# Regrouping K inside the core: sixteen DMA transfers per step against identity products on TensorE

### Which function is being tuned?

```python
# modulated_linear: per batch b, w_mod = w * style, scaled by demod
def modulated_linear(x, s, aff_w, aff_b, w, b):
    style = s @ aff_w.T + aff_b
    w_mod = w[None] * style[:, None, :]
    demod = rsqrt(sum(w_mod * w_mod, axis=2) + 1e-8)
    return einsum('bni,boi->bno', x, w_mod * demod[:, :, None]) + b
# first layer (B = 64, N = 128 tokens, F = 512, 16 heads of D = 32)
kx = modulated_linear(x, s, k_...).reshape(B, N, 16, 32)
q = k = v = kx                       # attention among the 16 heads of one token
A = softmax(einsum('bnhd,bnjd->bnhj', q, k) / sqrt(32))
x = x + modulated_linear(einsum('bnhj,bnjd->bnhd', A, v).reshape(B, N, F), s, o_...)
# second layer, of rank K = 30
U = (cond @ W_dec + b_dec).reshape(B, 513, 30)
param = einsum('bik,kj->bij', U, V)
x = x + einsum('bsd,bde->bse', x, param[:, :-1]) + param[:, -1][:, None]
```

### What was edited?

TensorE multiplies each 32-partition group of kn by a 32x32 block of the identity into the four banks of Gp, in the midst of the O projection, whose tiles are cut up around it. ScalarE copies two of these banks into kp, VectorE the other two, and the first layer's four tiles follow on VectorE without a break. kn, kq, aq and an change their layouts, so that each transfer of the result moves whole rows of 512 elements. The four placing transfers are shared by SyncE's and GpSimd's queues. The copies of the step's result (yb) go from ScalarE to VectorE, and the order of hi, x and lo at the start of the step changes. The first step's K is still moved by transfers.

```diff
-        kn_v = kn.rearrange("p (m q n) -> p m q n", m=KT, q=Q)
+        kn_v = kn.rearrange("p (q m n) -> p m q n", m=KT, q=Q)
-        an_v = an.rearrange("p (m q n) -> p m q n", m=KT, q=Q)
+        an_v = an.rearrange("p (q m n) -> p m q n", m=KT, q=Q)
+        def group(a, part, col):
+            return a[D * part:D * (part + 1), TOK * col:TOK * (col + 1)]
+        def kp_group(k):
+            return kp[:, :, :, :].rearrange("p g c (k m n) -> p k m (g c) n", k=4, n=2)[:, k]
+        def regrouped(k):
+            return g_bank(k).rearrange("p (m a n) -> p m a n", m=KT, n=2)
 # SyncE
-                if nxt:
-                    sp.wait_ge(act_k, 4 * (t + 2))
-                    sp.wait_ge(dve_kp, t + 1)
-                    for k in range(4 - GD):
-                        for q in range(Q):
-                            sp.dma_start(kq_s[D * q:D * (q + 1), :, k, :], kn_v[D * k:D * (k + 1), :, q, :])\
-                              .then_inc(k_moved, 16)
...
-                    for q in range(Q):
+                    sp.wait_ge(act_kp, 2 * (t + 1))
+                    for q in range(2):
                         p = slice(32 * q, 32 * (q + 1))
                         sp.dma_start(bds[p, q, :], kp[p, :, :, :].rearrange("p g c e -> p (g c e)"))\
...
-                        sp.dma_start(an_v[D * k:D * (k + 1), :, q, :], aq_s[D * q:D * (q + 1), :, k, :])\
-                          .then_inc(a_moved, 16)
+                        sp.dma_start(group(an, k, q), group(aq, q, k)).then_inc(a_moved, 16)
 # TensorE
+                def regroup_k():
+                    pe.wait_ge(act_k, 4 * (t + 2))
+                    pe.wait_ge(dve_sub, 4 * (t + 1))
+                    for k in range(4):
+                        p = slice(D * k, D * (k + 1))
+                        for q in range(Q):
+                            last = pe.matmul(g_bank(k)[D * q:D * (q + 1), :], ident[p, p], group(kn, k, q),
+                                             start=True, stop=True)
+                        last.then_inc(pe_kq, 1)
...
-                    for tiles in ((0, 1), (2,), (3,)):
-                        project(1, tiles, w_bank, pe_o, bank_free, part_ready)
+                    for i in range(3):
+                        o_part(0, i)
+                        o_part(1, i)
+                    for i in range(3):
+                        o_part(2, i)
+                    if nxt:
+                        regroup_k()
+                    for m in range(3):
+                        o_part(m, 3)
+                    for i in range(KT):
+                        o_part(3, i)
                 if cur:
                     pe.wait_ge(act_v, 4 * (t + 1))
+                    if nxt:
+                        pe.wait_ge(act_kp, 2 * (t + 1))
+                        pe.wait_ge(dve_kp, t + 2)
 # ScalarE
                 def x_with_bias(i):
-                    act.wait_ge(dve_lo, 4 * (t + 1) + i + 1)
+                    if i >= 2:
+                        act.wait_ge(dve_lo, 4 * (t + 1) + i + 1)
...
-                        if i == 2:
-                            x_with_bias(0)
-                    for i in range(1, KT):
-                        x_with_bias(i)
+                        if i < 2:
+                            x_with_bias(i)
+                    x_with_bias(2)
+                    x_with_bias(3)
...
-                    for i in range(KT):
+                    for i in range(3):
                         attended_hi(i)
                 if nxt:
                     k_out(2)
                     k_out(3)
+                if prev:
+                    attended_hi(3)
...
-                        act.wait_ge(k_moved, 64 * (4 - GD) * (t + 1))
-                        act.wait_ge(k_moved_pool, 64 * GD * (t + 1))
+                        for k in range(2):
+                            act.wait_ge(pe_kq, 4 * t + k + 1)
+                            act.activation(kp_group(k), regrouped(k), ACT.Copy).then_inc(act_kp, 1)
...
-                        act.activation(yb_v[:, b, :], g_bank(b), ACT.Copy).then_inc(act_y, 1)
 # VectorE
                 def styled_lo(i):
+                    if i < 2:
+                        dve.wait_ge(act_xtb, 4 * (t + 1) + i + 1)
                     dve.wait_ge(act_hi, 4 * (t + 1) + i + 1)
...
-                if cur:
-                    row_maxima(0)
                 if nxt:
                     styled_lo(3)
                 if cur:
+                    row_maxima(0)
...
-                if prev:
-                    first_layer(0)
-                    first_layer(1)
                 if nxt:
-                    dve.wait_ge(k_moved, 64 * (4 - GD) * (t + 1))
-                    dve.wait_ge(k_moved_pool, 64 * GD * (t + 1))
-                    dve.tensor_copy(kp[:, :, :, :].rearrange("p g c (h n) -> p h (g c) n", n=2), kq_v).then_inc(dve_kp, 1)
+                    for k in range(2, 4):
+                        dve.wait_ge(pe_kq, 4 * t + k + 1)
+                        last = dve.tensor_copy(kp_group(k), regrouped(k))
+                    last.then_inc(dve_kp, 1)
                 if prev:
-                    first_layer(2)
-                    first_layer(3)
+                    for m in range(KT):
+                        first_layer(m)
...
+                    for b in range(Q):
+                        dve.wait_ge(pe_y, 4 * (t - 1) + b + 1)
+                        dve.tensor_copy(yb_v[:, b, :], g_bank(b)).then_inc(dve_y, 1)
```

More of the change, by code:

```diff
@@ L58, in cond_resid_kernel @@
     E = 2 * H
-    GD = 2
-    GA = 8
+    AS = 8
     DQ = 2
@@ L102, in cond_resid_kernel @@
         bd_probs = p_diag.rearrange("p (c g q e) -> p c g q e", c=Q, g=GG, q=Q)
-        kn_v = kn.rearrange("p (m q n) -> p m q n", m=KT, q=Q)
+        kn_v = kn.rearrange("p (q m n) -> p m q n", m=KT, q=Q)
         kq_v = kq.rearrange("p (h c n) -> p h c n", h=H, n=2)
-        kq_s = kq.rearrange("p (m k n) -> p m k n", m=KT, k=4)
         v_v = vt.rearrange("p (g q d) -> p g q d", g=GG, q=Q)
         aq_v = aq.rearrange("p (h c n) -> p h c n", h=H, n=2)
-        aq_s = aq.rearrange("p (m k n) -> p m k n", m=KT, k=4)
-        an_v = an.rearrange("p (m q n) -> p m q n", m=KT, q=Q)
+        an_v = an.rearrange("p (q m n) -> p m q n", m=KT, q=Q)
         yb_v = yb.rearrange("p (q f) -> p q f", q=Q)
@@ L202, in cond_resid_kernel @@
         k0_moved, cleared_p = sem("k0_moved"), sem("cleared_p")
-        k_moved, k_moved_pool = sem("k_moved"), sem("k_moved_pool")
-        k_placed = sem("k_placed")
+        pe_kq, act_kp = sem("pe_kq"), sem("act_kp")
+        k_placed, k_placed_pool = sem("k_placed"), sem("k_placed_pool")
         a_moved, a_moved_pool = sem("a_moved"), sem("a_moved_pool")
@@ L210, in cond_resid_kernel @@
         pe_hilo = sem("pe_hilo")
-        act_hi, act_xtb, act_k, act_v, act_exp, act_aq, act_ahi, act_z, act_y, act_bp = (
-            sem(n) for n in ("act_hi", "act_xtb", "act_k", "act_v", "act_exp", "act_aq", "act_ahi", "act_z", "act_y", "act_bp"))
+        act_hi, act_xtb, act_k, act_v, act_exp, act_aq, act_ahi, act_z, act_bp = (
+            sem(n) for n in ("act_hi", "act_xtb", "act_k", "act_v", "act_exp", "act_aq", "act_ahi", "act_z", "act_bp"))
         dve_sub, dve_rsum, dve_inv, dve_prob, dve_turned = (
             sem(n) for n in ("dve_sub", "dve_rsum", "dve_inv", "dve_prob", "dve_turned"))
-        dve_lo, dve_max, dve_bp, dve_bs, dve_alo, dve_x1, dve_kp = (
-            sem(n) for n in ("dve_lo", "dve_max", "dve_bp", "dve_bs", "dve_alo", "dve_x1", "dve_kp"))
+        dve_lo, dve_max, dve_bp, dve_bs, dve_alo, dve_x1, dve_kp, dve_y = (
+            sem(n) for n in ("dve_lo", "dve_max", "dve_bp", "dve_bs", "dve_alo", "dve_x1", "dve_kp", "dve_y"))
         def steps(eng, body):
@@ L308, in body @@
                         sp.wait_ge(dve_alo, 4 * t)
-                    for n in range(16 - GA):
+                    for n in range(AS):
                         k, q = n // Q, n % Q
-                        sp.dma_start(an_v[D * k:D * (k + 1), :, q, :], aq_s[D * q:D * (q + 1), :, k, :])\
-                          .then_inc(a_moved, 16)
+                        sp.dma_start(group(an, k, q), group(aq, q, k)).then_inc(a_moved, 16)
                     if prev:
@@ L318, in body @@
                     for b in range(Q):
-                        sp.wait_ge(act_y, 4 * (t - 1) + b + 1)
+                        sp.wait_ge(dve_y, 4 * (t - 1) + b + 1)
                         sp.dma_start(out[Q * (t - 1) + b], yb_v[:, b, :]).then_inc(stored[b], 16)
@@ L352, in _ @@
                 for q in range(Q):
-                    pool.dma_start(kq_s[D * q:D * (q + 1), :, k, :], kn_v[D * k:D * (k + 1), :, q, :])\
-                        .then_inc(k0_moved, 16)
+                    pool.dma_start(group(kq, q, k), group(kn, k, q)).then_inc(k0_moved, 16)
             pool.wait_ge(pe_u, 2 * CH)
@@ L360, in body @@
                 if nxt:
[L362 to L367, removed]
+                    pool.wait_ge(pe_s, 4 * (t + 1))
```

(88 more changed lines are left out.)

### What does the profiler show before the change?

The page is one execution under the profiler, slowest core; times in us unless marked ns, Lnnn a source line. Parts: engine busy times, 40 slices in busy tenths (PEclk is TensorE's granted clock), DMA queues, the critical chain, the costliest instruction groups (busy, mean ns, idle before and its releaser), DMA issues.

```text
span 774.2 us, 19118 instructions
## 1 busy us (share of the span) xinstructions
PE 682.3 (88%) x7582; PEld 563.9 (73%) x7582; DVE 513.6 (66%) x1198; ACT 511.8 (66%) x1202; POOL 172.5 (22%) x286
## 2 busy tenths in 40 slices
PE   4999687599999998999996999989998999897766
PEld 4676366587878787887775787878787878786555
DVE  2153384585959595959594686868686869592942
ACT  4364154586959695959593777777777878682651
POOL 5104302222221313040404022222222222213020
PEclk9799878799999999999998999999999999998889
DMA  8967932618291829182825546383728282916241
GB/s 237 354 211 176 294 110 71 162 35 213 70 234 47 217 67 222 56 213 69 211 76 145 143 116 173 84 204 86 202 59 230 58 229 51 237 33 133 68 124 55
DMA packets 97385, 111.79 MB, mean 144 GB/s; under 512 B 14196, under 2 KB 71620, under 8 KB 95376
## 3 DMA queue, kind: packets, MB, share of 16 engines
q1 hardware_dynamic: 88528, 92.90, 43.3%
q0 software_dynamic: 8768, 17.66, 9.7%
HBM read 40.26 MB, written 20.97 MB: 79 GB/s over the span
## 4 chain that ended last, share of the span: by engine, by line
PE 44%; DVE 13%; ACT 13%; SPq 13%; DMA 12%; issue 4%; ACTq 0%; DVEq 0%
PE Wp L451 25%; SPq L288 9%; DVE lo L960 6%; ACT arena L761 5%; DMA arena<-arena 5%; DVE arena L1062 4%; PE Gp L618 4%; ACT hi L784 3%; DMA u_scratch<-arena 3%; DMA arena<-in_L_cond_W_dec_dram 2%; PE Wp L526 2%; DVE kp L1077 2%; PE Gp L545 2%; PE Wp L608 2%; SPq L267 2%
## 5 line engine op out<-in xcount | busy, mean ns | idle before, releaser
L451 PE MATMUL Wp<-hi,w_hi 128*128 128x512 f32 x496 | 197.2, 398 | 15.3 <-DVE lo L978 6.6
L451 PE MATMUL Wp<-lo,w_hi 128*128 128x512 f32 x496 | 195.4, 394 | 0.0
L451 PE MATMUL Wp<-hi,w_lo 128*128 128x512 f32 x496 | 195.4, 394 | 0.0
L366 POOL DMA_DIRECT2D arena<-arena x120 | 73.2, 618 | 378.8 <-ACT arena L761 373.1
L451 PEld LDWEIGHTS Wp<-hi,w_hi 128*128 128x128 f32 x496 | 94.7, 191 | 37.2 <-ACT hi L784 12.5
L960 DVE SCALAR_TENSOR_TENSOR lo<-Wp,par,hi 128x128 fp32r<-128x128 f32 x240 | 64.7, 342 | 73.8 <-ACT hi L740 73.8
L451 PEld LDWEIGHTS Wp<-hi,w_lo 128*128 128x128 f32 x496 | 94.5, 191 | 20.0
L451 PEld LDWEIGHTS Wp<-lo,w_hi 128*128 128x128 f32 x496 | 94.8, 191 | 19.5
L376 POOL DMA_DIRECT2D arena<-arena x128 | 69.6, 552 | 127.3 <-ACT arena L823 127.1
L761 ACT ACTIVATE arena<-Wp,bias,par 128x128 f32<-128x128 f32 x240 | 88.2, 457 | 13.8 <-PE Wp L451 13.6
L823 ACT ACTIVATE arena<-Gp 128x512 f32<-128x512 f32 x64 | 37.3, 599 | 78.4 <-PE Gp L599 44.4
(11 more groups left out here) (99 smaller groups left out, 896.4 us busy)
## 6 DMA issues: line engine op xcount, KB each, us to landing
arena<-arena POOLq DMA_DIRECT2D x264, 64.0 KB, 3.9
arena<-in_x_dram SPq DMA_DIRECT2D x16, 1024.0 KB, 6.6
out_dram<-arena SPq DMA_DIRECT2D x64, 256.0 KB, 3.5
arena<-arena SPq DMA_DIRECT2D x248, 64.0 KB, 2.7
arena<-in_L_cond_W_dec_dram SPq DMA_DIRECT2D x64, 240.0 KB, 6.5
arena<-kp SPq DMA_DIRECT2D x60, 256.0 KB, 5.2
u_scratch<-arena SPq DMA_DIRECT2D x4, 1024.0 KB, 9.0
ust<-u_scratch SPq DMA_DIRECT2D x16, 256.0 KB, 3.7
```

What stands on the lines that cost most here:

```text
L366: pool.dma_start(kq_s[D * q:D * (q + 1), :, k, :], kn_v[D * k:D * (k + 1), :, q, :])\
L451: last = pe.matmul(bank(m), a[w][:, i, m * P:(m + 1) * P], b[:, i, :], start=(i == 0 and n == 0), stop=(i == KT - 1 and n == 2))
```

### What were the times without the change?

| | |
|---|---|
| median of 3 runs | 774.18 us (768.18 to 776.28) |
| the profiled execution, its own time | 776.05 us |
| its span | 774.2 us |
| granted TensorE clock, mean | 0.952 |
| busy: TensorE (PE) | 682.3 us, 88% |
| busy: VectorE (DVE) | 513.6 us, 66% |
| busy: ScalarE (ACT) | 511.8 us, 66% |
| busy: GpSimd (POOL) | 172.5 us, 22% |

### Faster or slower?

Change in run time: -2.8%.

| | before | after |
|---|---|---|
| median on the same chip | 771.18 us (4 runs, 768.14 to 776.28) | 750.23 us (4 runs, 746.13 to 752.27) |
| ratio | | 0.9715, interval 0.9637 to 0.9793 |
| span of the profiled execution | 774.2 us | 750.4 us |
| its granted TensorE clock, mean | 0.952 | 0.967 |

What follows compares the result with a forecast made beforehand. TensorE was taken as the bound, busy nearly throughout the steps of about 39.7 us and idled once a step by the chain of waits behind K's transfers. 774 - 18 - 10 - 6 + 18 = 758 us, range 745 to 775.

Steps and rivals of the forecast that it cites:

- The price of the sixteen products: Regrouping K on TensorE, which has no slack: sixteen added products of 512 columns cost 1.2 us a step, 18 us in 15 steps.
- The other side: Products of different k do not overlap on TensorE: 55 us added against 34 gained, 795 us; slower by over 1%: 0.12.
- The wait of the second layer for the first: TensorE at L608 waits for the first layer's last two tiles, held behind K's copy into kp; all 18.3 us expected back.
- The wait before the scores: TensorE at L545: kp placed some 10 us earlier, only the last result's bank wait stays; 10 of 16.6 us back.
- The copies moved to VectorE and the new order: ScalarE's four result copies, 2.07 us before the next step's hi, leave; lo and x take most back: 0.4 us a step.
- its starting point: The time of the kernel before, 774 us, from which the forecast's gains were subtracted and to which its cost was added.

### Why was the prediction right?

The prediction was 758 us with a range of 745 to 775; the kernel took 750.23 us. The direction and the mechanism held: K's transfers and the copy into kp stood in the chain that ended last, and taking them out made the kernel 2.9% faster (ratio 0.9715, interval 0.9637 to 0.9793). How the gain spreads over the steps was forecast wrongly. Point by point:

- **The main cause** is that K's trip, from ScalarE's output to the block diagonal that the scores read, no longer lies open. Before, it did so in the first step, where no O projection covers it: from the first scores to the first second layer it took 78.7 us before and 70.2 after. It did so again in two of the thirteen steps that follow, of 45.60 and 42.45 us, and a third, of 41.71, paid for the clock that had fallen in the first of them. These three had 11.2 us over the ordinary step of 39.51 us; after, no step is long. With K's move alone, the result copies and the order as before, the kernel took 754.59 us, a ratio of 0.971, and no step was long. With the copies, the order, longer rows and an early x load but K still by transfers, it took 760.89 us, 12 us above the changed kernel on the same chip. All four traced kernels that move K by transfers have such steps; in all four with K through TensorE the longest is 40.5 us, and that one does the products twice.
- **The price of the sixteen products**, taken as 1.2 us a step, was 1.16 us by the trace, and 1.20 us more a step when they were done twice. The forecast took row groups and column groups to run side by side at once. The other side, that they would not and that the kernel would take 795 us at 3.70 us a step, did not come. The Trainium skill ("TensorEngine Tiling (Array Packing)", Tiling Modes) has sixteen independent 32x32 tiles; the trace agrees, with 1.16 us against 3.70 for as many columns in four column groups.
- **The wait of the second layer for the first**, 18.3 us, all of it expected back: 17.1 us came back. But the forecast read it as a cost of every step. It was 6.7 us in one step, 3.5 in another, and 0.3 to 0.8 in the other twelve that K's move could mend. The forecast's terms come to a gain of about 1.1 us a step; the ordinary step went from 39.51 to 39.32 us. With K's move alone it went to 40.03: TensorE waited 1.98 us a step before, but with 1.16 us of added products it then waited 1.29 us a step for ScalarE's x. The total came out because the waits had been summed over the whole span, the late steps among them. To that extent it was luck.
- **The wait before the scores**, 16.6 us, of which 10 were counted: 15.7 us came back. This term was too small by nearly 6 us.
- **The copies moved to VectorE and the new order**, counted as 0.4 us a step, 6 us: done alone they shorten the ordinary step by 0.57 us and the thirteen steps by 8.3 us (ratio 0.984). TensorE's wait for x behind the scores (12.0 us, 5.5 before) kept the whole change from gaining more.
- **What the sum left out** is TensorE's wait of 5.2 us for x in the first step and the clock. After its idle stretches TensorE ran below full clock: 5.37 us for scores that take 3.70. The early x load gained nothing in the first step (78.0 us against 78.7), because K's trip stood behind the wait for x.
- **The size**: the forecast gain was 16 us, the measured one 21 between the medians and 24 between the profiled executions. Of the 8 us by which the forecast was too high, 3 are its starting point, 774 us, where the four runs have a median of 771.18. That the rest is made up of the terms that were too small or left out is argued, not measured.

Not settled: why GpSimd pauses for 2.64 us after its first transfer, which makes K late in two steps. Both pauses lie within four copies of VectorE that run at the same time, and in the kernel with the new copies and order the pauses stand at the same two steps. That speaks for the copies as the cause. But they run in every step and as a rule only slow the issues (5.04 us for eight against 4.35), and no run moved them. Nor did a run isolate the placing of kp by two queues, which took 8.0 us in the first step against 9.3.

### What carries over to other kernels?

A sum of waits over a loop says little until it is spread over the steps: list the starts of one instruction in successive steps first, and cost a change in the ordinary step, in the long ones and in the first and last by themselves. A move that is no gain in the ordinary step (here 0.5 us worse) can still win by taking a dependence on a transfer's timing out of the loop. When a wait is taken away, look at what stood second: the early x load only uncovered the wait for K, and K's move only uncovered, in the ordinary step, a wait for ScalarE's x.

### What did the runs show of the hardware?

- Sixteen float32 products of 32x32 by 512 columns, in four row and four column groups, took 1.16 us, against 3.70 us for as many columns in four column groups of 128 rows.
- GpSimd's issue of transfers stopped for 2.64 us after the first of eight, twice in the kernel before and twice in that with the new order, each time while VectorE ran four copies of 32x1024 from SBUF to SBUF. Eight issues took 4.35 us without these copies, 5.04 beside them and 7.0 with the pause.
- Where a 1 MB load went out amidst transfers of 64 KB, the copy that needs them started 6.4 us after the last issue, against 3.3 us without the load (6.5 and 3.1 in the kernel with the new copies and order).
- A copy of 128x512 from PSUM took 0.60 us on ScalarE (L868) and 0.68 us on VectorE (L1132).

```profile
L868 ACT ACTIVATE arena<-Gp 128x512 f32<-128x512 f32 x64 | 38.2, 597 | 73.5 <-PE Gp L636 73.5
...
L1132 DVE COPY arena<-Gp 128x512 f32<-128x512 f32 x64 | 39.7, 682 | 33.7 <-PE Gp L664 33.7
```
